# Causal grouped attention: the mask added by VectorE's sum-and-maximum instead of by a TensorE product

**Profiler page.** How to read it: one execution, slowest core, us unless ns; L and a number is a source line. 1 busy time by engine, 2 the same in 40 slices (tenths; PEclk the granted TensorE clock), 3 DMA queues, 4 the chain that set the end, 5 groups by cost and what they waited for, 6 DMA issues and landing times. The chain is left out here.

```text
span 1903.2 us, 28623 instructions
## 1 busy us (share of the span) xinstructions
PE 1755.4 (92%) x9993; PEld 1198.4 (63%) x10004; DVE 1125.9 (59%) x2621; ACT 988.2 (52%) x1911; POOL 359.4 (19%) x370
## 2 busy tenths in 40 slices
PE   5899999999999999999688987599999999998998
PEld 3455555875885786687355654457757667576655
DVE  4532237657765774765867885866566565654422
ACT  2211137757666655765668785446466465663110
POOL 1032213004022111301110541720020100200212
PEclk9899999999999999999899998799999999998999
DMA  6044120000000000000220004040000000000210
GB/s 258 8 148 145 39 79 1 1 1 12 1 1 12 2 1 1 1 1 2 99 91 2 2 2 158 9 126 1 1 12 1 12 1 1 1 1 1 78 34 33
DMA packets 21773, 65.61 MB, mean 34 GB/s; under 512 B 2961, under 2 KB 6001, under 8 KB 19201
## 3 DMA queue, kind: packets, MB, share of 16 engines
q1 hardware_dynamic: 21632, 63.79, 9.6%
HBM read 62.43 MB, written 1.34 MB: 34 GB/s over the span
## 5 line engine op out<-in xcount | busy, mean ns | idle before, releaser
L847 PE MATMUL l1x_ps_o<-l1x_probsT,l1x_v 128*128 128x128 f32 x1408 | 178.0, 275 | 0.0
L847 PEld LDWEIGHTS l1x_ps_o<-l1x_probsT,l1x_v 128*128 128x128 f32 x1408 | 167.5, 192 | 1.4 <-issue 1.4
L731 ACT ACTIVATE l1x_probs<-l1x_ps_s,l1x_small 128x640 f32<-128x640 f32 (+1 forms) x128 | 120.1, 938 | 83.9 <-DVE l1x_small L554 82.9
L722 ACT ACTIVATE l1x_probs<-l1x_probs,l1x_small 128x640 f32<-128x640 f32 (+1 forms) x128 | 113.2, 884 | 78.6 <-DVE l1x_small L574 78.3
L552 DVE TENSOR_REDUCE l1x_small<-l1x_ps_s 128x1 f32<-128x640 f32 (+1 forms) x128 | 113.8, 889 | 60.9 <-PE l1x_ps_s L822 60.7
L847 PE MATMUL l3x_ps_o<-l3x_probsT,l3x_v 128*128 128x128 f32 x1024 | 135.6, 275 | 0.2 <-DVE l3x_probsT L570 0.2
L819 PE MATMUL l1x_ps_s<-l1x_kT,l1x_qT 128*128 128x512 f32 x256 | 133.0, 601 | 0.2
L722 ACT ACTIVATE l3x_probs<-l3x_probs,l3x_small 128x512 f32<-128x512 f32 x128 | 92.7, 725 | 73.7 <-DVE l3x_small L574 73.7
L819 PE MATMUL l3x_ps_s<-l3x_kT,l3x_qT 128*128 128x512 f32 x256 | 131.0, 593 | 0.0
L847 PEld LDWEIGHTS l3x_ps_o<-l3x_probsT,l3x_v 128*128 128x128 f32 x1024 | 124.6, 192 | 2.2 <-issue 1.4
L1234 PE MATMUL l0f_ps_u<-l0f_xnT,weights 128*128 128x512 f32 (+1 forms) x272 | 124.7, 604 | 0.0
(11 more groups left out here) (411 smaller groups left out, 3671.1 us busy)
## 6 DMA issues: line engine op xcount, KB each, us to landing
l0f_gate<-l0f_gate_rows SPq DMA_DIRECT2D x32, 256.0 KB
weights<-in_ctxT SPq DMA_DIRECT2D x10, 512.0 KB, 4.2
weights<-in_l0f_d SPq DMA_DIRECT2D x1, 2176.0 KB, 23.5
weights<-in_l0f_g SPq DMA_DIRECT2D x1, 2112.0 KB, 15.4
weights<-in_l0f_u SPq DMA_DIRECT2D x1, 2112.0 KB, 19.9
l0x_ctxT<-in_ctxT SPq DMA_DIRECT2D x4, 512.0 KB, 9.0
l0x_ctx<-in_ctx SPq DMA_DIRECT2D x4, 512.0 KB, 9.7
weights<-in_l1x_wq SPq DMA_DIRECT2D x1, 2048.0 KB, 8.2
```

Of the source, the lines that this page charges most:

```text
L722: nc.scalar.activation(value, value, ACT.Copy, scale=rinv[:, u:u + 1]).then_inc(shares_ready, 1)
L731: nc.scalar.activation(probs[:, x % 3, 0:keys(j)], src, ACT.Exp, bias=negmax[:, u:u + 1], scale=query_rs(u) if rope else -1.0, accum_out=r ...
L847: last = nc.tensor.matmul(ps_o[:, h, :], v[:, k, g * HD:(g + 1) * HD], probsT[:, u % 2, k, :], start=(k == 0), stop=(k == n - 1))
```

**Starting point.**

- median of three runs: 1901.49 us
- the profiled execution: its own time, span: 1904.97 us, 1903.2 us
- mean granted clock of TensorE over the span: 0.975
- busy: TensorE products, weight loads: 1755.4 us (92%), 1198.4 us (63%)
- busy: VectorE, ScalarE, GpSimd: 1125.9 us (59%), 988.2 us (52%), 359.4 us (19%)
- causal mask product, L822, x128: 219 ns median, first at 306.9 us, last at 886.8 us
- VectorE reduction, L552, x128: 113.8 us
- ScalarE exponent from PSUM, L731, x128: 120.1 us
- granted clock in 306 to 890 us: 0.99

**Reference program.**

```python
k_full = jnp.concatenate([k_ctx, k], axis=1)
v_full = jnp.concatenate([v_ctx, v], axis=1)
k_full = jnp.repeat(k_full, rep, axis=2)
v_full = jnpp_repeat = jnp.repeat(v_full, rep, axis=2)
i = jnp.arange(L)[:, None]
j = jnp.arange(L)[None, :]
causal = jnp.where(j > i, -jnp.inf, 0.0).astype(x.dtype)
mask = jnp.concatenate([jnp.zeros((L, T), x.dtype), causal], axis=1)
scale = 1.0 / np.sqrt(HEAD_DIM)
scores = jnp.einsum('blhd,bmhd->bhlm', q, k_full) * scale + mask
probs = jax.nn.softmax(scores, axis=-1)
out = jnp.einsum('bhlm,bmhd->blhd', probs, v_full)
out = out.reshape(B, L, NUM_HEADS * HEAD_DIM)
return out @ wo
```

**Modification.** The bf16 identity, the bf16 triangle and the mask product go. `later` becomes an fp32 row block of 768 columns, zeros but for the triangle in its last 128. VectorE's sum-and-maximum reads the scores in PSUM and the last 640 or 768 columns of that block in SBUF, writes the sum to the probabilities' buffer in SBUF and the row maximum beside it; the negation moves to the small multiplication behind it. It waits for the transposes of three tiles back, since it now is the first to write that buffer. ScalarE's exponent reads and writes the probabilities' buffer in place. The scores of a tile, and the first projections of the next batch, wait for the maximum of the tile that held the PSUM half, no longer for its exponent.

```diff
@@ -366,7 +366,7 @@
-            ident16, later = sb("ident16", [P, P], BF16), sb("later", [P, P], BF16)
+            later = sb("later", [P, KT * P])
@@ -466,8 +466,8 @@
-                nc.vector.tensor_copy(ident16[:], ident[:]).then_inc(setup, 1)
-                nc.vector.tensor_scalar(later[:], triu[:], -1e30, None, ALU.mult).then_inc(setup, 1)
+                nc.vector.memset(later[:, 0:(KT - 1) * P], 0.0).then_inc(setup, 1)
+                nc.vector.tensor_scalar(later[:, (KT - 1) * P:KT * P], triu[:], -1e30, None, ALU.mult).then_inc(setup, 1)
@@ -549,9 +549,13 @@
-                    c = link(nc.vector.tensor_reduce(negmax[:, u:u + 1], ps_s[:, u % 2, 0:keys(j)], AX_X, ALU.max, negate=True))
+                    if x >= 3:
+                        dve.wait_ge(probsT_psum, x - 2)
+                    c = link(nc.vector.tensor_tensor_reduce(probs[:, x % 3, 0:keys(j)], ps_s[:, u % 2, 0:keys(j)],
+                                                            later[:, KT * P - keys(j):KT * P], 1.0, -3e38, ALU.add, ALU.max,
+                                                            negmax[:, u:u + 1]))
                     dve.wait_ge(dve_chain, c)
-                    nc.vector.tensor_scalar(negmax[:, u:u + 1], negmax[:, u:u + 1], query_rs(u), None, ALU.mult).then_inc(max_ready, 1)
+                    nc.vector.tensor_scalar(negmax[:, u:u + 1], negmax[:, u:u + 1], query_rs(u), -1.0, ALU.mult, ALU.mult).then_inc(max_ready, 1)
@@ -725,9 +729,9 @@
                 act.wait_ge(max_ready, x + 1)
-                if x >= 3:
+                if x >= 3 and not rope:
                     act.wait_ge(probsT_psum, x - 2)
-                src = ps_s[:, u % 2, 0:keys(j)] if rope else masked[:, u % 2]
+                src = probs[:, x % 3, 0:keys(j)] if rope else masked[:, u % 2]
@@ -770,7 +774,7 @@
-                    pe.wait_ge(probs_ready if rope else max_ready, b * U - 1 + i // 2)
+                    pe.wait_ge(max_ready, b * U - 1 + i // 2)
@@ -814,12 +818,11 @@
-                    pe.wait_ge(probs_ready if rope else max_ready, x - 1)
+                    pe.wait_ge(max_ready, x - 1)
                 lhs = qT[:, j, g * REP + h, :]
                 last = nc.tensor.matmul(ps_s[:, u % 2, 0:M], lhs, kT[:, g, 0:M], start=True, stop=True)
                 if rope:
-                    nc.tensor.matmul(ps_s[:, u % 2, M:keys(j)], lhs, kT[:, g, M:keys(j)], start=True, stop=False)
-                    last = nc.tensor.matmul(ps_s[:, u % 2, M + j * P:keys(j)], ident16[:], later[:], start=False, stop=True)
+                    last = nc.tensor.matmul(ps_s[:, u % 2, M:keys(j)], lhs, kT[:, g, M:keys(j)], start=True, stop=True)
                 last.then_inc(scores_ready, 1)
```

**Predicted.** The prediction took TensorE to bound the causal attention stage. From 1901.5 us it took 6.4 us for the mask products and 0.5 us for waits for the exponent, giving 1894.6 us, with a range of 1889.5 to 1898.5.

**Effect.** Run time stayed within half a per cent, down by 0.48%.

The changed kernel takes 1893.8 us (median of 6 runs, 1891.9 to 1895.2) against 1901.97 us for the kernel before in the same comparison (6 runs). The ratio is 0.9952, with a 95% interval of 0.9941 to 0.9963: 7.0 to 11.2 us less, 9.1 us at the ratio itself and 8.2 us between the medians. The prediction said 6.9 us less.

The account below looks back on a forecast made before the run.

Parts of the forecast that it names:

- Which engine bounds the stage: Causal attention stage: TensorE sets the pace, busy 573.08 of 584 us; other engines' steps matter only if TensorE waits.
- The price of the product: TensorE's stream, each score tile: removing the mask product lets the transposes start 0.05 us earlier, by starts, not records.
- The alternative of 0.10 us for weight load and columns together: TensorE's stream: if the weight load also drops out, up to 0.1 us a tile is saved, 12.8 us.
- VectorE's sum-and-maximum costs what the plain reduction did: VectorE, each tile: the sum-and-maximum costs no more than the reduction, about 830 and 965 ns.
- A collision with GpSimd: VectorE's sum-and-maximum, SBUF operand and output, stretches beside GpSimd; TensorE waits, 12.8 us more, 1914 us; slower: chance 0.05.
- The earlier release of the score banks is worth nothing: Score banks in PSUM come free one exponent earlier, about 1 us; TensorE hardly waited for them, so no time.
- A few waits for the exponent that would go: Causal attention stage: a few waits for the exponent disappear, 0.5 us less.
- product term: TensorE's stream in the causal attention: mask product removed from 128 tiles at 0.05 us each, 6.4 us less.
- The exponent reads SBUF and not PSUM: ScalarE's exponent in each causal attention tile reads SBUF after the change; this gives no time.

**Why the prediction was right, and which of its small steps were not.**

**The main cause is the mask product's place in TensorE's stream, 0.062 us in each tile where TensorE sets the pace, 6.9 us in all.** The change shortened the step from one tile to the next by 60 to 65 ns in 111 of 127 steps and left the other 16 together 0.3 us longer. With that product alone taken out of the old kernel, nothing else changed and the causal mask left out, the same 111 steps became shorter by the same 6.9 us, and the kernel was 6.7 us faster (ratio 0.9965, 0.9952 to 0.9979). The change with the product put back had each of these steps within 3 ns of the kernel before. The whole change, compared twice with the kernel before, gave 0.9952 (0.9941 to 0.9963) and 0.9965 (0.9951 to 0.9979). The stage from the first to the last score product took 580.6 us before, 574.0 and 573.9 us in two profiles of the changed kernel, 573.2 us with the product alone taken out and 580.7 us with the change and the product put back.

**Which engine bounds the stage: right for 111 of the 127 steps.** The prediction took TensorE, busy 573 of 584 us, as the pace of the stage and let only instructions in its stream count. With 512 more of these products the stage grew by 24.1 us while VectorE's and ScalarE's work stayed as it was, and with the product gone VectorE's 388 us and ScalarE's 369 us, a little more than before, still fitted beside it. The first four steps of each of the four batches are different: TensorE waits there for VectorE and ScalarE. Four more products in each of these tiles did not lengthen them (0.6 us less in all), and the change did not shorten them. The prediction counted all 128 tiles.

**The price of the product: right in kind, a fifth too small.** The prediction read it from the distance between starts, 0.05 us, and not from the record, 0.22 us, which would have given 28 us. Read in nanoseconds the product held 56 ns, and the first transpose behind it about 6 ns more than without it, so its removal was worth 62 ns in a steady tile. In all 128 tiles that would be 7.9 us; in the 111 steps that gained it was 6.9 us, where the prediction had 6.4 us. Five of these products in a row also took 56 ns each. The Trainium skill's page "TensorE: Matmul & The Clock Gate", section "Back-to-back issue gap", gives N / 2.4 + 2.5 ns, 56 ns at 128 columns, for an isolated matmul and about 81 ns for a sustained stream of weight loads and matmuls. Here every product had its own weight load and the trace shows 56 ns, so it agrees with the first figure and not with the second. The alternative of 0.10 us for weight load and columns together did not come: 512 products would have cost 51 us, and the kernel with them was 24 us slower.

**VectorE's sum-and-maximum costs what the plain reduction did: right.** At 640 and 768 columns 830 and 965 ns were forecast, from the other attention's 692 ns at 512 columns, and 822 and 956 ns were measured, against 821 and 957 ns for the reduction. A read of the accumulator, 83 ns, comes behind it, but the small multiplication by the query's factor starts 0.87 us after the instruction's start, as it did 0.86 us after the reduction's.

**A collision with GpSimd: did not happen.** The prediction's strongest way to a slower kernel was that the sum-and-maximum, with an operand and its output in SBUF, would be stretched while GpSimd works. The longest of the 128 sum-and-maximums took 958 ns with GpSimd busy 104 us in the stage, and the mean at 768 columns is 956 ns, so none of that shape was stretched.

**The earlier release of the score banks is worth nothing: right to a few tenths.** The changed kernel with the old, later release took 1894.86 us beside 1897.22 us for the changed kernel itself in the same comparison, and in the profile its stage took 574.2 us against 574.0 and 573.9 us. TensorE's products waited for no score bank before or after; only its weight loads did, 0.7 us in all before the change.

**A few waits for the exponent that would go, 0.5 us: wrong, and small.** The prediction took another 0.5 us off its sum for them. The 16 steps in which TensorE waits became 0.3 us longer with the change, not 0.5 us shorter. With the product alone taken out they became 0.5 us shorter, so the rest of the change may cost some tenths there; one profile of it does not settle that. TensorE's waits for ScalarE's normalized probabilities were 0.5 us before and 0.6 us after, and those for VectorE's copy of the transposes rose from 1.4 to 2.8 us, in three places. Single tenths of this mean little: in the old kernel with nothing but an added memset the two sums were 0.8 and 1.9 us. The forecast of 6.9 us less was made of a product term of 6.4 us, too small by 0.5 us, and a wait term of 0.5 us with the wrong sign, and the stage gave 6.6 us. That the sum came so close is in part luck: a price too small and a count of tiles too large also offset each other.

**The exponent reads SBUF and not PSUM: the prediction named this and gave it no time, which holds, but its price went up.** It takes 920 and 1027 ns from SBUF against 885 and 992 ns from PSUM, 35 ns more in each tile, 4.5 us of ScalarE's time. In the 111 steady steps it costs nothing, since with the product put back they are as long as before. The Trainium skill's page "VectorE: DVE Perf Modes", section "The TRN2 errata", gives ScalarE a fixed part of 224 cycles from SBUF and 172 from PSUM at 1.2 GHz; an estimate from it is 52 cycles, 43 ns. The trace agrees in direction, with 35 ns.

**What is not settled: up to about 2.5 us of the whole program's difference.** The first comparison gave 9.1 us where the stage gave 6.6 us, and the change with the product put back was 2.7 us faster than the kernel before (ratio 0.9986, 0.9977 to 0.9995) with a stage of the same length. No second cause shows in the attention's tiles: with the product put back the 111 steady steps are the same as before, and the other 16 are 0.2 us longer together; 3.2 us of the 3.4 us by which that profile is shorter lie ahead of the first score product. The length of that stretch goes largely by its granted clock and not by the kernel: from 305.3 to 305.9 us at 0.96 in three profiles, 301.1 us at 0.98 in another, with the changed kernel in both groups. An edit of the old kernel that only adds a memset of 0.59 us came out at 0.9992 (0.9983 to 1.0), and the second comparison of the changed kernel gave 6.7 us. Whether the rest of the change shifts how often the clock falls, or whether it was the build or chance, one or two profiles of a kernel don't tell.

**What to carry to other kernels.**

Where TensorE has no idle time, an instruction taken from its stream is worth the distance between starts that it holds, not its record: here 0.056 us, and 0.006 us more at its neighbour, and not 0.22 us. Where TensorE waits, as in the first steps of each batch, it is worth little or nothing (0.5 us over 16 steps with the product alone taken out); so count the steps that have no wait, here 111 of 127, and multiply only those. A tiny product that only adds a constant to PSUM can be moved into a pass that VectorE makes anyway, if a fused form costs what the plain reduction costs, as it did here (822 against 821 ns). A gain of a third of a per cent is better read from the stage where the code differs, between the same two instructions of both traces, and best step by step, than from the span, since the stretch ahead of the stage alone differed by 4 us between two executions of one kernel.

**What the runs showed of the hardware that was not expected.**

- bf16 products of 128 columns, each with its own weight load, follow one another every 56 ns, while the records of a product and of its load last 219 and 98 ns. The loads do not show in that distance.
- ScalarE's exponent in place in SBUF takes 35 ns more than the same exponent from PSUM, at 640 and at 768 columns alike, so the added time does not grow with the columns between these two sizes.
- The granted clock from 260 to 273 us was 0.74 in one profile of the changed kernel and 1.00 in another, the same code at the same place, behind 3.25 us without products in both.
- The same kernel's steady steps repeat to a few nanoseconds from one execution to another, also where the granted clock elsewhere differs: an old kernel with an added memset had 111 steps within 3 ns of those before.
